# First stage with transposes and products in turns, other unit counts for w_out, later loads and scales in the second product

### What does this kernel compute?

```python
# per batch row: x is [T=2048, D=2048]; NS=256 states, hidden 8192
Bu_re, Bu_im = x @ (gamma*B_re).T, x @ (gamma*B_im).T
h[t] = A * h[t-1] + Bu[t]                    # complex, A = mag * exp(i theta)
y = H_re @ C_re.T - H_im @ C_im.T + D_vec * x
x = layernorm(x + y)
def act_quant(a):    s = 127 / clip(max|a| of the row, 1e-5); return round(a*s) / s
def weight_quant(w): s = clip(mean|w|, 1e-5);  return clip(round(w/s), -1, 1) * s
g = x * rsqrt(mean(x^2) + eps) * norm_w
value, gate = split(act_quant(g) @ weight_quant(w_gv).T)     # w_gv [16384, 2048]
h = value * silu(gate)
x = layernorm(x + act_quant(h) @ weight_quant(w_out).T)      # w_out [2048, 8192]
```

### What does the change do?

In the first stage `columns` and `mix` are done step by step in turns, and `rows` uses two pairs of banks in turns. ACT does one more sum before the second activation of a chunk. The 64 tiles of w_out are summed in units 0 to 20 (four in the first, three in the others) and quantized in the 41 units from 22 to 62 (one or two in each). In the third stage the half of a piece that ACT rounds is made first, two residual loads are issued later, and the second half of the scales is made at the end of q = 0 on DVE and spread by PE in the first product of q = 1.

```diff
-SUM_UNITS = 30
+SUM_UNITS = 21
...
 def sum_items(u):
-    if u < 4:
-        return [3 * u, 3 * u + 1, 3 * u + 2]
-    if u < SUM_UNITS:
-        return [4 + 2 * u, 5 + 2 * u]
-    return []
+    return [i for i in range(3 * u + 1, 3 * u + 4) if u < SUM_UNITS] if u else [0, 1, 2, 3]
...
 def quant_items(u):
-    v = u - SUM_UNITS - 1
-    return [2 * v, 2 * v + 1] if 0 <= v < NO // 2 else []
+    v, over = u - SUM_UNITS - 1, UNITS - SUM_UNITS - 2
+    return list(range(NO * v // over, NO * (v + 1) // over)) if 0 <= v < over else []
...
                 residual(0)
-                pieces(0, 11, 14)
+                pieces(0, 11, 16)
                 residual(1)
-                pieces(0, 14, 16)
-                residual(2)
                 for q in range(4):
                     if q + 1 < 4:
-                        pieces(q + 1, 0, 16)
+                        pieces(q + 1, 0, 8)
+                        if q == 0:
+                            residual(2)
+                        pieces(q + 1, 8, 16)
                     store(2 * q)
                     if 2 * q + 3 < 8:
                         residual(2 * q + 3)
...
-                                            bank(2, 2).rearrange("p (a t) -> p a t", a=8), -MAGIC, None,
+                                            bank(0 if dh else 2, 2).rearrange("p (a t) -> p a t", a=8), -MAGIC, None,
...
                 for c in range(CH):
-                    if c + 1 < CH:
-                        columns(c + 1)
                     for tt in range(2):
                         i = 2 * c + tt
-                        v.wait_ge(s_xd, i + 1)
                         for hf in range(2):
+                            if c + 1 < CH:
+                                columns(c + 1, 2 * tt + hf)
+                            v.wait_ge(s_xd, i + 1)
                             v.wait_ge(s_mix, 2 * i + hf + 1)
...
-                    for b in range(2):
-                        if a == 0 and b == 0 and q == 0:
+                    if q == 0:
+
+                        if a == 0:
+                            v.wait_ge(s_pe, 7 * 2 * UNITS)
+                        elif a >= 2:
+                            v.wait_ge(s_hr, a - 1)
+                        v.tensor_tensor(QU[a % 2].rearrange("p (j t) -> p j t", j=2),
+                                        hl[:, 1024:2048].rearrange("p (j t) -> p j t", j=2),
+                                        K2[0].unsqueeze(1).broadcast_to([128, 2, 512]), OP.mult).then_inc(s_hm, 1)
+                    for b in range(2 if q else 1):
+                        if a == 0 and q == 0:
                             v.wait_ge(s_kp, 2)
...
-                                            hl[:, 1024:2048].rearrange("p (j t) -> p j t", j=2),
-                                            K2[0].unsqueeze(1).broadcast_to([128, 2, 512]), OP.mult).then_inc(s_hm, 1)
-                            continue
...
-                        v.wait_ge(s_hm, 2 * i + b + 1)
+                        v.wait_ge(s_hm, 2 * i + b + 1 if q else 2 * i + 2)
...
+                quantize(0, 3)
                 highest(1)
-                for a in range(3, 16):
+                for a in range(4, 16):
...
-                    if q == 0:
-                        scales(1)
-                        scale_rows(1)
...
+                    if q == 0:
+                        scales(1)
                     if more:
                         norm(2 * q + 1)
+                    if q == 0:
+                        scale_rows(1)
...
-                    for n in mine[8:10]:
+                    for n in mine[8:11]:
                         absum(n)
                     for tt in range(2):
                         a_.wait_ge(s_cs, c + 1)
                         a_.activation(V[tt], V[tt], AF.Identity, scale=c_cs[:, tt:tt + 1],
                                       bias=c_mag_p).then_inc(s_u, 1)
-                    for n in mine[10:]:
+                    for n in mine[11:]:
...
-                    a_.wait_ge(s_hm, 2 * a + 2)
+                    a_.wait_ge(s_hm, 2 * a + 1)
...
-                def columns(c):
-                    for tt in range(2):
-                        i = 2 * c + tt
+                def columns(c, k):
+                    tt, g = k // 2, k % 2
+                    i, n = 2 * c + tt, 4 * c + k
+                    if g == 0:
                         t.wait_ge(s_x[i % 4], 16 * (i // 4 + 1))
-                        for g in range(2):
-                            n = 4 * c + 2 * tt + g
-                            if n:
-                                t.wait_ge(s_xev, n)
-                            for a in range(8):
-                                ins = t.transpose(ps[:, a * 128:(a + 1) * 128],
-                                                  X[i % 4][:, (8 * g + a) * 128:(8 * g + a + 1) * 128], c_id[:])
-                            ins.then_inc(s_xtr, 1)
+                    if n:
+                        t.wait_ge(s_xev, n)
+                    if k == 0 and c >= 2:
+                        t.wait_ge(s_uev, 4 * (c - 1))
+                    for a in range(8):
+                        ins = t.transpose(ps[:, a * 128:(a + 1) * 128],
+                                          X[i % 4][:, (8 * g + a) * 128:(8 * g + a + 1) * 128], c_id[:])
+                    ins.then_inc(s_xtr, 1)
...
+                    if 4 * c + k:
+                        t.wait_ge(s_z, 4 * c + k)
...
                 def rows(c):
-                    for tt in range(2):
-                        t.wait_ge(s_u, 2 * c + tt + 1)
-                        for g in range(2):
-                            n = 4 * c + 2 * tt + g
-                            if n:
-                                t.wait_ge(s_uev, n)
-                            for a in range(8):
-                                ins = t.transpose(ps[:, 1024 + a * 128:1024 + (a + 1) * 128],
-                                                  V[tt][:, (8 * g + a) * 128:(8 * g + a + 1) * 128], c_id[:])
-                            ins.then_inc(s_utr, 1)
+
+                    for k in range(4):
+                        tt, g = k // 2, k % 2
+                        n = 4 * c + k
+                        if g == 0:
+                            t.wait_ge(s_u, 2 * c + tt + 1)
+                        if n >= 2:
+                            t.wait_ge(s_uev, n - 1)
+                        if k == 1:
+                            t.wait_ge(s_xev, 4 * min(c + 2, CH))
+                        for a in range(8):
+                            ins = t.transpose(bank(0 if g else 2, 2)[:, a * 128:(a + 1) * 128],
+                                              V[tt][:, (8 * g + a) * 128:(8 * g + a + 1) * 128], c_id[:])
+                        ins.then_inc(s_utr, 1)
...
-                columns(0)
+                for k in range(4):
+                    columns(0, k)
                 inputs(0)
                 for c in range(CH):
-                    if c + 1 < CH:
-                        columns(c + 1)
-                    mix(c)
+                    for k in range(4):
+                        if c + 1 < CH:
+                            columns(c + 1, k)
+                        mix(c, k)
                     if c + 1 < CH:
                         inputs(c + 1)
                     rows(c)
                             t.wait_ge(s_kr, 2)
                         elif k == 2 and q:
                             t.wait_ge(s_dP3, 2 * q)
+                            t.wait_ge(s_kr, 4)
                         elif k == 2:
                             t.wait_ge(s_c12, 2 * UNITS)
                             t.wait_ge(s_m2, 2)
                             t.wait_ge(s_dP6, 2 * q + 2)
                         else:
                             t.wait_ge(s_dP7, 2 * q + 2)
-                            if q == 0:
-                                t.wait_ge(s_kr, 4)
                         if k >= 4:
                             t.wait_ge(s_sf3, 4 * q + (3, 1, 2, 4)[k - 4])
                         for b in range(8):
-                            if n == 2:
+                            if n == 1:
                                 t.wait_ge(s_pk, 2 * UNITS - 2)
                                 t.wait_ge(s_c12, 2 * UNITS)
                                 peaks(1)
-                            elif q == 0 and k == 6 and b == 6:
-                                t.wait_ge(s_dP7, 2)
+                            elif q == 1 and k == 1 and b == 4:
+                                t.wait_ge(s_dP3, 2)
                                 scale_rows(1)
                             if k <= 3:
                                 piece = b if k == 1 else 8 + b
```

(62 more changed lines are left out.)

### What does the profiler show before the change?

One profiled execution on the slowest core, in us unless ns is written; L12 is line 12 of the kernel. 1 busy time (PEld: TensorE's weight loads), 2 busy tenths in 40 slices (PEclk: granted clock), 3 DMA queues, 4 the chain that ended last, 5 costly groups with the idle time before them and its releaser, 6 DMA issues.

```text
span 3080.7 us, 38570 instructions; the slowest of 8 cores (3071.8 to 3080.7 us)
## 1 busy us (share of the span) xinstructions
PE 2604.9 (85%) x12124; PEld 1240.1 (40%) x12132; DVE 2026.0 (66%) x2908; ACT 1359.0 (44%) x1266; POOL 817.9 (27%) x708
## 2 busy tenths in 40 slices
PE   4344434279999999999999999999979799999998
PEld 2233323234444444444444444444434344444443
DVE  4655565566677666768888888888878626547212
ACT  2655656655444444446666566666450110300302
POOL 1121111023333334334444444444410000000000
PEclk9667766689999999999999999999999899999999
DMA  8988888987656566556777777777687487676754
GB/s 275 317 279 265 265 281 272 316 258 231 195 191 204 189 197 200 188 180 178 220 221 221 220 221 220 221 221 220 184 291 222 143 269 236 218 244 202 236 152 157
DMA packets 176427, 694.83 MB, mean 226 GB/s; under 512 B 15202, under 2 KB 72802, under 8 KB 117858
## 3 DMA queue, kind: packets, MB, share of 16 engines
q1 hardware_dynamic: 89716, 530.87, 52.5%
q0 software_dynamic: 86512, 161.50, 20.3%
HBM read 595.84 MB, written 96.47 MB: 225 GB/s over the span
## 4 chain that ended last, share of the span: by engine, by line
PE 73%; DVE 12%; issue 6%; DMA 6%; POOL 2%; ACT 1%; DVEq 0%; SPq 0%; POOLq 0%; ACTq 0%
PE ps L1359 44%; PE ps L1414 22%; DMA RNG<-w2sp 3%; PE ps L1252 2%; DMA RNG<-wgv 2%; PE ps L1234 2%; PE ps L1221 2%; PE ps L1266 1%; DVE AFR L607 1%; DVE E L556 1%; DMA RNG<-hsp 1%; DVE E L773 1%; POOL E L384 1%; DVE AFR L545 1%; DVE AFR L519 1%
## 5 line engine op out<-in xcount | busy, mean ns | idle before, releaser
L1359 PE MATMUL ps<-AFR,E 128*128 128x512 f16 x7168 | 1554.8, 379 | 48.6 <-DVE E L773 40.8
L1359 PEld LDWEIGHTS ps<-AFR,E 128*128 128x128 f16 x7168 | 699.1, 98 | 902.7 <-issue 67.6
L1414 PE MATMUL ps<-RNG,AFR 128*128 128x512 fp8e4 x3584 | 782.3, 381 | 30.1 <-DMA RNG<-w2sp 17.3
L1414 PEld LDWEIGHTS ps<-RNG,AFR 128*128 128x128 f16 x3584 | 351.2, 98 | 460.6 <-issue 45.1
L375 POOL TENSOR_TENSOR E<-E 128x512 f32<-128x512 f32 x128 | 190.6, 1489 | 703.4 <-DVE E L795 703.4
L1021 ACT ACTIVATE RNG<-RNG 128x2048 f32<-128x2048 f32 x128 | 243.3, 1901 | 103.0 <-DMA RNG<-wgv 102.8
L1140 ACT ACTIVATE E<-E 128x2048 f32<-128x2048 f32 x14 | 26.7, 1910 | 548.7 <-DVE E L893 548.1
L1096 ACT ACTIVATE RNG<-RNG,cols 128x2048 f32<-128x2048 f32 x128 | 266.7, 2085 | 1.8 <-DVE cols L650 1.8
L1266 PE MATMUL ps<-c_id,AFR 128*128 128x128 f32 x256 | 62.1, 424 | 208.7 <-ACT AFR L1086 171.2
L1103 ACT ACTIVATE RNG<-RNG,cols 128x2048 f32<-128x2048 f32 x64 | 134.1, 2095 | 201.2 <-DMA RNG<-wo 201.2
L381 POOL TENSOR_TENSOR E<-E 128x512 bf16<-128x512 f32 x128 | 173.3, 1354 | 134.8 <-ACT E L1129 134.8
(11 more groups left out here) (218 smaller groups left out, 2688.6 us busy)
## 6 DMA issues: line engine op xcount, KB each, us to landing
RNG<-wgv SPq DMA_DIRECT2D x256, 1024.0 KB, 9.4
RNG<-wo SPq DMA_DIRECT2D x128, 1024.0 KB, 7.1
RNG<-w2sp SPq DMA_DIRECT2D x224, 512.0 KB, 4.4
hsp<-E POOLq DMA_DIRECT2D x128, 256.0 KB, 3.5
w2sp<-RNG POOLq DMA_DIRECT2D x64, 448.0 KB, 5.8
RNG<-hsp POOLq DMA_DIRECT2D x53, 512.0 KB, 5.7
E<-x2sp POOLq DMA_DIRECT2D x8, 2048.0 KB, 13.7
out<-E POOLq DMA_DIRECT2D x7, 2048.0 KB, 11.5
```

What stands on the lines that cost most here:

```text
L1359: ins = t.matmul(bank((5 * n + bk) % 8), f[:, fw * 1024 + a * 128:fw * 1024 + (a + 1) * 128], aslot(p, sa)[:, a * 512:(a + 1) * 512], star ...
L1414: ins = t.matmul(bank(hb + 2 * tt + ds), op[:, kt * 256 + tt * 128:kt * 256 + (tt + 1) * 128], WR[n % 4][:, jj * 1024 + ds * 512:jj * 1024 ...
```

### How long did it take before?

| | before |
|---|---|
| time, median of 3 runs | 3085.77 us (3083.17 to 3168.58) |
| profiled execution, its own time | 3082.32 us |
| span of its slowest core | 3080.7 us (cores 3071.8 to 3080.7) |
| PE busy | 2604.9 us (85%) |
| DVE busy | 2026.0 us (66%) |
| ACT busy | 1359.0 us (44%) |
| POOL busy | 817.9 us (27%) |
| DMA moved | 694.83 MB, mean 226 GB/s |

### Did it help?

The kernel now needs 4.1% less time.

The kernel after takes 2958.06 us (median of 5; before 3083.17 us, median of 5 on the same chips): the ratio is 0.9591, 95% interval 0.9558 to 0.9625, so it is faster by 4.1%, 125 us. The prediction was 3010 us, 2990 to 3042. In some executions the cores of one die run at a lower granted clock and the time is some per cent longer; such runs, one of each kernel here, are left out of the ratios and of the times given for the experiments. The profiled execution took 2966.64 us itself, and its slowest core, number 7, stood out (2965.0 us, the median core 2951.8); where that matters, core 3 is shown too.

The account below looks back on a forecast made before the run. The prediction took a PE, DVE and ACT chain to bound the first-stage chunks, with transfers next. Its savings, 48 + 9 + 16 + 4 = 77 us off 3086, gave 3009, stated as 3010 us, range 2990 to 3042 us.

Parts of the forecast that it names:

- The bottleneck and where it goes: First-stage chunks: a chain through PE, DVE and ACT sets 64.9 us; it falls to about 50 us, then transfers bind.
- The floor of the transfers: First-stage chunks: transfers at 321 GB/s allow 57 to 58 us a chunk, about 48 us less over seven chunks.
- The unit counts: Second stage, quantizing w_out: only 23 of 41 units have two tiles, at 1.3 us each; saves about 9 us.
- The scales: PE's wait of 16 us for the second scales goes away, since they are made during other PE products.
- The start of the third stage: Where the third stage begins, the earlier half piece and later residual loads may give 4 us more.
- The other side: First-stage chunks, held by ACT's sums, give only 15 us; five-tile units delay PE; about 3065 us (within 2%: chance 0.25).

### Why the time fell further than was predicted

The main cause of the gain is in the first stage, and it is the turns. Before, a chunk of 256 rows took 64.9 us, set by a chain in which PE and DVE waited for each other; with half of the bytes of w_gv left out the period was the same 64.9 us. With transposes of the next chunk and products of this one in turns, and nothing else changed, the kernel took 3016.5 us against about 3084 us, 67 us less, with a period of 54.6 us. This and the other two parts, 32 us in the second stage and 26 us in the third, make the 125 us. Two steps of the prediction failed: the time that the transfers need in a chunk was taken too long, and what a wait costs in the second stage was taken as fixed.

**The bottleneck and where it goes: right.** It was said that the chain would fall from 65 to about 50 us and that the transfers would bind next. The chain after the change, laid bare by fetching half of the bytes, is 48.8 us; with all bytes the queues are 1.00 busy and the period is 54.6 us. The parts of the chain were a little off. The twelve steps of transposes and products were put at 41 us and take 36.8 in the trace (400.62 to 437.39 us). The transposes of x and the products with C (`columns` and `mix`) fell from 24.6 to 14.1 us with the turns alone, 10.5 of the 11 us forecast. The second transposes (`rows`) fell from 12.4 to 6.1 us, more than the 4 forecast, and part of that is TensorE's clock: eight transposes took 1.94 us before, where the granted clock was 0.50 (the level of 1.2 GHz), and 1.06 us at 1.00 (2.4 GHz). Over whole chunks the granted clock was 0.68 before, 0.70 to 0.72 with the turns alone and 0.75 in the kernel after.

**The floor of the transfers: mis-sized.** The prediction took 57 to 58 us a chunk and 48 us in all; the stage gave 65 to 71. It scaled the rate of one window of 80 us, 287 GB/s, as if it were the mean of a chunk, and took 321 GB/s as the ceiling. Four whole chunks before have 274 to 277 GB/s, and the queues went to 327 and 328 GB/s: 64.9 x 275 / 328 = 54.4 us, and 54.6 were measured. The floor can also be counted: a chunk brings 13 tiles of w_gv of 1 MiB, and two tiles of x in and two out, 17 MiB or 17.8 MB, and 17.8 MB at 328 GB/s are 54.4 us. Six periods at 10.3 us less are 62 us; the start and the work after the seventh chunk give the rest.

With the turns alone this floor was just reached, and that is chance: 64.9 - 10.5 = 54.4 us is also the length of the chain then. Followed back through that trace from 510 to 150 us, the work that ended last runs through PE and DVE without one wait for w_gv, and ACT waited 8 to 9 us for DVE in each chunk; in the kernel after, 69.6% of the same stretch is wait for w_gv. The second pair of banks for `rows` and the extra sum took the chain from 54 to 49 us, and the transfers kept the period where it was. No run took bytes away from the kernel with the turns alone, and none had the rest without the turns; that the chain is 54 us with the turns alone is read from its trace and from this sum.

The Trainium skill, HBM Reference, section Specifications (TRN2), gives about 358 GB/s to a core as its share when both cores of a domain stream. The rate here, with all eight cores running and part of the traffic written, stayed at 328 GB/s with the share at 1.00, so a floor made from that page's figure would have been too low: 17.8 MB at 358 GB/s are 49.7 us, an estimate.

**The unit counts: wrong, by what a wait costs.** The prediction said that each unit with two tiles costs its 1.3 us, so 23 of them instead of 32 save 9 us. Alone, the new counts saved 32 us, and PE's waits fell from 40.8 us in 32 to 13.6 us in 22. The step that failed is the fixed price. The waits fit the excess of DVE's list over PE's in a unit: PE's matmuls take 24.3 us, and with two tiles in every unit DVE came 1.2 us late every 25.5 us. In such a unit DVE is busy for 22.2 us and stands for 2.5 us more behind POOL, so the excess belongs to both. The five DVE operations that quantize one tile take 0.68 + 1.30 + 0.43 + 0.42 + 0.42 = 3.25 us. A unit with one tile is shorter by that, so DVE catches up: where units with one and with two tiles alternate, PE waits as little as 0.26 us in 48.8 us, and the five waits of 1.2 to 1.6 us all stand in the unit behind two that have two tiles each. The 22 waits are 0.6 us long on the mean, where 1.3 us had been put for each of 23. That the averaging is what does it is read from these two traces and the one experiment; no other spread of the tiles was tried.

**The scales: right.** PE's wait for the second half of the scales went from 16.0 us to nothing, since DVE makes them while PE has a product to do. It was counted in full. The edits of the third stage were run only together, so its share of the 26 us is read from the waits and not measured apart.

**The start of the third stage: mostly right, a little small.** The prediction put 4 us on the earlier half piece and the later residual loads. The wait for the first piece fell from 8.79 to 6.23 us and the second from 3.93 to 0.7 us; the waits for the stored weights fell from 15.4 us (mean of the eight cores, 13.4 to 17.8) to 12.3 us (6.6 to 20.6). Something that was not in the sum at all is what PE loses behind a long wait. Before the change, the granted clock was 1.00 up to the wait (which began at 2416.8 us), 0.63 in it and 0.64 in the 7.2 us behind it, up to 2440 us, and 1.00 again from there on:

```profile
2400.00:2440.00 40.00, 23.97 (x107) 12.40 (x106) 30.48 (x41) 0.00 (x0) 0.53 (x1) 0.79 0.34 107
2440.00:2480.00 40.00, 40.00 (x187) 18.17 (x186) 16.91 (x13) 18.77 (x17) 1.43 (x2) 1.00 0.65 201
```

In PE's timeline the 16 small matmuls right behind the wait took 3.75 us before:

```profile
2432.81 3.75 PE L1315 MATMUL ps<-RNG,c_one 128*128 128x128 f32 x16 [16.03 <-DVE RNG L744]
```

and, in the kernel after on core 3, without a wait:

```profile
2353.50 1.95 PE L1317 MATMUL ps<-RNG,c_one 128*128 128x128 f32 x16
```

The two durations are nearly as 2 to 1, as the clock's two levels, 1.2 and 2.4 GHz, are. The loss is small: 7.2 x (1 - 0.64) = 2.6 us, an estimate from these windows. In all the third stage gave 24 us within the whole change and 26 us alone, for 20 predicted.

**The other side: did not happen.** It was feared that the chunks would give only 15 us, held by ACT's order of sums waiting for transfers, and that five tiles in a unit, through a ring of four buffers, would leave PE waiting. The chunks gave 10.3 us each. In the second stage of the kernel after, up to 1110 us, PE waits only twice for more than a microsecond, 5.3 us at the first product and 2.0 us where the second scale is made, and both waits were there before (5.3 and 2.0 us).

The sum was 77 us and is 125 us: 17 to 23 us were missed in the first stage, 20 to 23 us in the second and 4 to 6 us in the third. The range and its middle were too slow by that.

### What carries over to other kernels?

When a chain of two engines that hand one buffer to and fro sets a period, put another independent pair of steps in its gaps before giving it a second buffer: here the turns alone brought the period from 64.9 to 54.6 us, which was all that the transfers allowed, and the second pair of banks on top of them brought no time that could be measured. An engine that waits in every period, next to queues that are 1.00 busy, can mean that two limits lie at the same place; the chain that ended last, and a run with half of the bytes, tell them apart. For the next limit, count the bytes of a period from the program and divide by the rate of a stretch in which the queues are full; don't scale the rate of a window that isn't a whole period. A small wait that repeats once in each period may be one engine's excess over another, and then evening out that engine's work removes more than its share of the waits.

### What was not expected of the hardware?

From 170 to 410 us the profiled core moved 327 to 328 GB/s in each window of 80 us, with a DMA share of 1.00 or 1.01, while all eight cores ran (cores 0, 3 and 5 moved 326, 331 and 328 GB/s over the same stretch); 321 GB/s had been the most in the windows read before. With the turns alone, ACT waited 8 to 9 us for another engine in each chunk and the queues stayed 0.99 to 1.00 busy from 170 to 410 us all the same (0.95 from 410 to 490), behind a ring of four buffers of 1 MiB, each of which takes 3.2 us at that rate.

TensorE's granted clock took a part in a chain of short steps: the same eight transposes took 1.94 us at 0.50 and 1.06 us at 1.00, and the granted clock over a chunk was 0.68 before and 0.75 after, with PE busy for 29.9 us of a chunk before and 24 to 26 us after.
